# Layer 3's grouped self-attention: half units, outputs divided behind the values product, key sum on GpSimd

## The diff under test

The stage gets its own programs for the four engines. Each bank with two heads' scores (a half unit) is scored, reduced and exponentiated by itself; four such banks take turns. The mask is one matmul per bank, not one per head. The probabilities are transposed undivided. The inverse sums are spread over columns by GpSimd, transposed by TensorE, kept by VectorE, and VectorE multiplies the outputs (128 x 128 for each unit) by them as it moves them out of PSUM. The projection accumulates unit by unit, and the residual sum reads it from PSUM. GpSimd adds up the four key groups, the values' copy moves ahead of the queries' rotation, and the clearing of the output banks ahead of the first scores.

```diff
@@ -2325,24 +2325,184 @@
         s3 = {x: sem(f"F3_{x}") for x in ("selected", "q", "k", "t", "summed", "v", "v_done", "x2", "zeroed")}
         M3 = Mlp(28, 0, range(E3), 2, E3, QUERIES)
-        A3f = attention(HD, False, UNITS // 2)
         q3, k3 = q_all[:, 0:4 * P], k_all[:, :].rearrange("p (j k) -> p j k", j=4)
         WQ3, WK3, WV3, WO3 = 0, 8 * D, 10 * D, 10 * D + 32
-        def score3f(u, banks, nk):
-            for jp, o in enumerate(banks):
+        UNITS_F = 4
...
+        inverse_q = xc[:, 0:HALF].rearrange("p (u j d) -> p u j d", u=UNITS_F, j=4)
+        inverse_sb = xc[:, HALF:]
+        def half_scores(h):
+            return ps[:, h % 4, :].rearrange("p (s k) -> p s k", s=2)
+        def score3f(pe, h):
+            if h >= 4:
+                until(pe, sf["exped"], h - 3)
+            for s in range(2):
+                nc.tensor.matmul(half_scores(h)[:, s, :], q3[:, tile(h // 2)], k3[:, 2 * (h % 2) + s, :], start=(s == 0), stop=False,
+                                 skip_group_check=True)
+            nc.tensor.matmul(half_scores(h), identb[:, :], qmaskb[:, :].unsqueeze(1).broadcast_to([P, 2, S]), start=False, stop=True,
+                             skip_group_check=True).then_inc(sf["scored"].sem, 1)
+        def turn3f(pe, u):
+            until(pe, sf["exped"], 2 * u + 2)
+            for c in range(2):
+                if u:
+                    until(pe, sf[("moved_v", "moved_a")[c]], u)
+                for j in range(4):
+                    mm = nc.tensor.transpose(ps[:, 4 + c, tile(j)], prob3[u % 3][:, j, tile(c)], ident[:, :])
+                mm.then_inc(sf["turned"].sem, 1)
+        def out3f(u):
+            return ps[:, 6 + u % 2, tile(u)]
+        def wide3f(u):
+            return ps[:, 6 + u % 2, tile((u + 1) % 4)]
+        def widen3f(pe, u):
+            until(pe, sf["spread"], u + 1)
+            if u >= 2:
+                until(pe, sf["divided"], u - 1)
+            nc.tensor.transpose(wide3f(u), inverse_q[:, u, :, :].rearrange("p j d -> p (j d)"), ident[:, :]).then_inc(sf["widened"].sem, 1)
+        def weigh3f(pe, u):
+            until(pe, sf["moved_v"], u + 1)
+            until(pe, sf["moved_a"], u + 1)
+            until(pe, sf["widened_sb"], u + 1)
+            for c in range(2):
+                for j in range(4):
+                    mm = nc.tensor.matmul(out3f(u)[32 * j:32 * j + HD, :], v_all[:, c, j * HD:(j + 1) * HD],
+                                          probT[:, u % 2, c, tile(j)], start=(c == 0), stop=(c == 1), skip_group_check=True)
+            mm.then_inc(sf["weighed"].sem, 1)
+        def out_project3f(pe, u):
+            until(pe, sf["exped"], 5)
+            until(pe, sf["divided"], u + 1)
+            mm = nc.tensor.matmul(ps[:, 0, 0:P], w3f[:, WO3 + u * D:WO3 + (u + 1) * D], onorm[:, tile(u)], start=(u == 0),
+                                  stop=(u == UNITS_F - 1))
+            if u == UNITS_F - 1:
+                mm.then_inc(sf["outed"].sem, 1)
+        def self_attention_pe(pe):
+            for h in range(5):
+                score3f(pe, h)
+            turn3f(pe, 0)
+            score3f(pe, 5)
+            widen3f(pe, 0)
+            score3f(pe, 6)
+            turn3f(pe, 1)
+            weigh3f(pe, 0)
+            score3f(pe, 7)
+            widen3f(pe, 1)
+            turn3f(pe, 2)
+            weigh3f(pe, 1)
+            widen3f(pe, 2)
+            out_project3f(pe, 0)
+            turn3f(pe, 3)
+            weigh3f(pe, 2)
+            widen3f(pe, 3)
+            out_project3f(pe, 1)
+            weigh3f(pe, 3)
+            out_project3f(pe, 2)
+            out_project3f(pe, 3)
+        def self_attention_act(act):
+            def exps(h):
+                u = h // 2
+                until(act, sf["maxed"], h + 1)
+                if u == 3:
+                    until(act, sf["turned"], 2)
                 for s in range(2):
-                    nc.tensor.matmul(o[:, s, :], q3[:, tile(u)], k3[:, 2 * jp + s, :], start=True, stop=True)
-                    last = nc.tensor.matmul(o[:, s, :], identb[:, :], qmaskb[:, :], start=False, stop=True, skip_group_check=True)
-            return last
-        A3f.score, A3f.before_weigh = score3f, clear_outputs
-        A3f.value = lambda u, c, j: v_all[:, c, j * HD:(j + 1) * HD]
-        A3f.wo = lambda i: w3f[:, WO3 + i * D:WO3 + (i + 1) * D]
-        A3f.output = lambda g: att[:, qry]
+                    j = 2 * (h % 2) + s
+                    ins = nc.scalar.activation(prob3[u % 3][:, j, :], half_scores(h)[:, s, :], ACT.Exp, bias=negmax[:, u % 2, j:j + 1],
+                                               accum_out=sums[:, u, j:j + 1])
+                ins.then_inc(sf["exped"].sem, 1)
+            def move(u):
+                until(act, sf["turned"], 2 * u + 2)
+                if u >= 2:
+                    until(act, sf["weighed"], u - 1)
+                nc.scalar.copy(probT[:, u % 2, 1, :], ps[:, 5, :]).then_inc(sf["moved_a"].sem, 1)
+            for h in range(4):
+                exps(h)
+            move(0)
+            exps(4)
+            exps(5)
+            move(1)
+            exps(6)
+            exps(7)
+            move(2)
+            move(3)
+        def self_attention_dve(v):
+            def maxima(h):
+                until(v, sf["scored"], h + 1)
+                if h >= 4:
+                    until(v, sf["exped"], h - 3)
+                nc.vector.tensor_reduce(negmax[:, h // 2 % 2, 2 * (h % 2):2 * (h % 2) + 2], half_scores(h), X, ALU.max,
+                                        negate=True).then_inc(sf["maxed"].sem, 1)
+            def invert(u):
+                until(v, sf["exped"], 2 * u + 2)
+                nc.vector.reciprocal(rsum[:, u, 0:4], sums[:, u, 0:4]).then_inc(sf["inverted"].sem, 1)
+            def move(u):
+                until(v, sf["turned"], 2 * u + 1)
+                if u >= 2:
+                    until(v, sf["weighed"], u - 1)
+                nc.vector.tensor_copy(probT[:, u % 2, 0, :], ps[:, 4, :]).then_inc(sf["moved_v"].sem, 1)
+            def keep_wide(u):
+                until(v, sf["widened"], u + 1)
+                nc.vector.tensor_copy(inverse_sb[:, tile(u)], wide3f(u)).then_inc(sf["widened_sb"].sem, 1)
+            def divide(u):
+                until(v, sf["weighed"], u + 1)
+                until(v, sf["widened_sb"], u + 1)
+                nc.vector.tensor_tensor(onorm[:, tile(u)], out3f(u), inverse_sb[:, tile(u)], ALU.mult).then_inc(sf["divided"].sem, 1)
+            for h in range(4):
+                maxima(h)
+            invert(0)
+            maxima(4)
+            invert(1)
+            move(0)
+            maxima(5)
+            keep_wide(0)
+            maxima(6)
+            invert(2)
+            move(1)
+            maxima(7)
+            keep_wide(1)
+            divide(0)
+            move(2)
+            invert(3)
+            keep_wide(2)
+            divide(1)
+            move(3)
+            keep_wide(3)
+            divide(2)
+            divide(3)
+        def self_attention_pool(pool):
+            for j in range(4):
+                rows = slice(32 * j, 32 * j + 32)
+                if j == 0:
+                    pool.wait_ge(s3["t"], 2)
+                ins = nc.gpsimd.tensor_tensor(k3[rows, j, :], c_sb[rows, 0, 0:S], d_sb[rows, 0, 0:S], ALU.add)
+            ins.then_inc(sf["keyed"].sem, 1)
+            for u in range(UNITS_F):
+                until(pool, sf["inverted"], u + 1)
+                nc.gpsimd.tensor_copy(inverse_q[:, u, :, :], rsum[:, u, 0:4].unsqueeze(2).broadcast_to([P, 4, 32])).then_inc(sf["spread"].sem, 1)
         def l3_ffn_pe(pe):
             heated_norm_pe(pe, 10, xT, x_ready(7), 1, 2)
@@ -2361,10 +2521,12 @@
                     at = WQ3 + D * (4 * w + i)
                     mm = nc.tensor.matmul(ps[:, 2 * w, tile(i)], w3f[:, at:at + D], hT[:, qry], start=True, stop=True)
                 mm.then_inc(s3["q"], 1)
-            pe.wait_ge(s3["summed"], 2)
+            clear_outputs(pe)
+            until(pe, sf["keyed"], 1)
+            pe.wait_ge(s3["summed"], 1)
             pe.wait_ge(s3["v_done"], 1)
-            stream_pe(pe, A3f)
-            heat(7, 6)
+            self_attention_pe(pe)
+            heat(1, 6)
             heated_norm_pe(pe, 12, h1T, None, 7, 2, has_mean=False)
             logits_pe(pe, 12, E0 + E1 + E2, E3, r3["logits"])
             heat(7, 14)
@@ -2377,7 +2539,7 @@
         def l3_ffn_act(act):
             norm_act(act, 10, xT, None)
             norm_act(act, 11, h1T, norm_ready(10), has_mean=False, following=ACT.Exp)
-            stream_act(act, A3f)
+            self_attention_act(act)
             norm_act(act, 12, h1T, lambda e, i: e.wait_ge(s3["x2"], 1), has_mean=False, following=ACT.Exp)
             softmax_act(act, E3, r3["shifted"], r3["exped"], qry_ts)
             warm(act, ACT.Silu)
@@ -2400,12 +2562,8 @@
             for r in range(2):
                 v.wait_ge(s3["k"], r + 1)
```

(27 more changed lines are left out.)

## The program it belongs to

```python
def _L3_ffn_ref(x, ln1_w, ln2_w, wqkv, wo, gate_w, w13, w2):   # x: (4, 256, 128)
    NH, NKV, HD = 16, 4, 8
    h = _rmsnorm(x, ln1_w)
    qkv = jnp.einsum('bsh,oh->bso', h, wqkv)
    ...
    q = _apply_rope(q, cos, sin)
    k = _apply_rope(k, cos, sin)
    k = jnp.repeat(k, NH // NKV, axis=2)
    v = jnp.repeat(v, NH // NKV, axis=2)
    scores = jnp.einsum('bqhd,bkhd->bhqk', q, k) * HD ** (-0.5)
    scores = jnp.where(causal[None, None], scores, jnp.finfo(scores.dtype).min)
    probs = jax.nn.softmax(scores, axis=-1)
    attn = jnp.einsum('bhqk,bkhd->bqhd', probs, v).reshape(B, S, NH * HD)
    x = x + jnp.einsum('bso,ho->bsh', attn, wo)
    h = _rmsnorm(x, ln2_w).reshape(-1, HID)
    ...   # router and experts
```

## Baseline

| what | value |
|---|---|
| median of 3 runs | 695.22 us (694.88 to 699.07) |
| the profiled execution's own time | 690.75 us |
| its span on the slowest core (3); all cores | 689.0 us; 680.3 to 689.0 us |
| busy over the span: PE, DVE, ACT, POOL | 89%, 58%, 46%, 12% |
| second projection of the queries ends | 637.24 us |
| first score matmul starts (core 3) | 639.54 us |
| the last values product of the attention ends | 661.4 us |
| the sum with the residual starts (L2423) | 663.62 us |
| first matmul of norm 12 that needs it starts (L337) | 665.35 us |
| granted TensorE clock, 639.5 to 644.5 us | 0.66 |
| granted TensorE clock, 644.5 to 665.4 us | 1.00 |
| PE busy in 639.5 to 644.5, 644.5 to 651.3, 651.3 to 661.5 us | 4.96, 5.96, 7.10 us |

### Its profile

How to read it: one execution, slowest core, us unless ns; L and a number is a source line. 1 busy time by engine, 2 the same in 40 slices (tenths; PEclk the granted TensorE clock), 3 DMA queues, 4 the chain that set the end, 5 groups by cost and what they waited for, 6 DMA issues and landing times.

```text
span 689.0 us, 16689 instructions; the slowest of 8 cores (680.3 to 689.0 us)
## 1 busy us (share of the span) xinstructions
PE 614.1 (89%) x7033; PEld 417.7 (61%) x7033; DVE 398.8 (58%) x771; ACT 320.0 (46%) x966; POOL 80.2 (12%) x116
## 2 busy tenths in 40 slices
PE   9489999999999799999979998899978869998777
PEld 4146666444545567767657776768965537776536
DVE  4598734555533667676488889554154664433744
ACT  3246664222323867764587776431313623432441
POOL 3311110000001000010001001010006003320100
PEclk9799999999999999999999999989986999998999
DMA  7788606000201100000200000060031040005000
GB/s 202 187 192 245 210 3 244 2 0 0 104 0 35 30 2 1 2 2 2 62 1 2 2 2 2 3 244 2 1 117 33 0 126 19 4 4 184 1 1 5
DMA packets 34938, 39.24 MB, mean 57 GB/s; under 512 B 14256, under 2 KB 32560, under 8 KB 33968
## 3 DMA queue, kind: packets, MB, share of 16 engines
q1 hardware_dynamic: 34864, 38.17, 18.6%
HBM read 31.28 MB, written 4.78 MB: 52 GB/s over the span
## 4 chain that ended last, share of the span: by engine, by line
PE 73%; DVE 14%; ACT 5%; issue 4%; DMA 2%; POOL 1%; SPq 0%; DVEq 0%; ACTq 0%; POOLq 0%
PE ps L1368 7%; PE ps L1397 5%; PE ps L1352 4%; PE ps L1408 4%; PE ps L1168 4%; PE ps L1180 4%; PE ps L1169 4%; PE ps L380 2%; PE ps L806 2%; PE ps L313 2%; PE ps L2073 2%; PE ps L337 2%; PE ps L1717 2%; PE ps L1379 2%; PE ps L1696 2%
## 5 line engine op out<-in xcount | busy, mean ns | idle before, releaser
L1471 DVE TENSOR_REDUCE negmax<-ps 128x4 f32<-128x1024 f32 (+1 forms) x64 | 69.5, 1087 | 46.2 <-PE ps L1368 45.8
L1445 ACT ACTIVATE prob<-ps,negmax 128x256 f32<-128x256 f32 (+1 forms) x176 | 76.9, 460 | 24.0 <-DVE negmax L1471 23.9
L1197 ACT ACTIVATE prob<-ps 128x512 f32<-128x512 f32 (+1 forms) x36 | 19.8, 549 | 68.0 <-PE ps L1132 44.6
L1207 DVE TENSOR_TENSOR prob<-prob,ps 128x512 f32<-128x512 f32 (+1 forms) x36 | 22.6, 628 | 46.3 <-ACT prob L1197 46.1
L873 DVE TENSOR_REDUCE km<-ps 128x2 f32<-128x512 f32 x64 | 40.9, 686 | 9.7 <-PE ps L766 8.9
L380 PE MATMUL ps<-identb 128*128 128x512 bf16 x132 | 43.2, 446 | 0.0
L1517 POOL COPY probT<-rsum 128x1024 f32<-128x1024 f32 x16 | 16.7, 1041 | 201.5 <-DVE rsum L1503 201.5
L1445 ACT ACTIVATE km<-ps,negmax 128x256 f32<-128x256 f32 (+1 forms) x80 | 35.0, 463 | 10.2 <-DVE negmax L1471 10.1
L1445 ACT ACTIVATION_READ_ACCUMULATOR prob<-ps,negmax 128x1 f32 x176 | 38.2, 217 | 0.0
L1180 PE MATMUL ps<-prob,mA 128*128 128x512 f32 (+1 forms) x88 | 34.5, 489 | 3.3 <-DVE prob L1212 2.4
L1168 PE MATMUL ps<-hT,mA 128*128 128x512 f32 (+1 forms) x88 | 36.0, 491 | 1.0 <-DVE km L1108 0.6
(11 more groups left out here) (376 smaller groups left out, 1269.4 us busy)
## 6 DMA issues: line engine op xcount, KB each, us to landing
arena<-in_e SPq DMA_DIRECT2D x2, 4096.0 KB, 13.4
arena<-qkscratch SPq DMA_DIRECT2D x16, 256.0 KB, 4.9
qkscratch<-arena SPq DMA_DIRECT2D x16, 192.0 KB, 4.7
mA<-in_m SPq DMA_DIRECT2D x1, 3072.0 KB, 12.0
w<-in_w SPq DMA_DIRECT2D x1, 2240.0 KB, 18.4
mA<-v_all SPq DMA_DIRECT2D x32, 64.0 KB, 2.1
w<-in_relv SPq DMA_DIRECT2D x1, 2048.0 KB, 9.6
mA<-in_m SPq DMA_DIRECT2D x1, 1920.0 KB, 12.2
```

Source lines behind the costliest of these rows:

```text
L1445: last = nc.scalar.activation(A.probs(u)[:, nk * i:nk * i + nk], ps[:, 2 * (u % 2) + p, :].rearrange("p (s k) -> p s k", s=2)[:, s, 0:nk], ...
L1471: nc.vector.tensor_reduce(negmax[:, u % 2, :], s, X, ALU.max, negate=True).then_inc(A.maxed.sem, 1)
```

## Forecast, written ahead of the run

One chain was taken to set the end, with TensorE bounding the stage's middle. Savings of 5.3 us (start and middle) and 0.6 us (tail) summed to 5.9 us, giving 689.3 us, between 686.5 and 693.0.

## Timing with the edit

New time over old: 0.986, so faster.

| | before | changed |
|---|---|---|
| median of 4 runs each, us | 696.35 (694.88 to 699.07) | 688.23 (682.67 to 689.48) |
| ratio, 95% interval | | 0.986 (0.981 to 0.990) |
| profiled execution's own time, us | 690.75 | 688.42 |
| spans of the cores, us | 680.3 to 689.0 | 676.5 to 686.5 |

A forecast was written before the change was run, and what follows sets the result against it.

The forecast's parts named there:

- within 1%: Whole kernel: time within 1% of the time before, chance 0.66; faster by over 1% had 0.31, slower 0.03.
- The stage is bound by one chain: Whole stage: one chain sets the end, no slack shows behind it, so a microsecond saved is one saved at the end.
- Start: Ahead of the first score: four GpSimd key sums of 0.76 us each, first score near 638.9 instead of 639.54 us: 0.6 us.
- Middle: First score to projection's end: TensorE bounds it, ending near 658.0 instead of 663.3 us; 5.3 us saved with the earlier start.
- The allowance for waits: Middle of the stage: 1.5 us of waits added to TensorE's own work.
- Low clock: Middle of the stage: 0.9 us of low clock added, half of what the 0.66 clock cost before.
- Tail: Behind the projection: copy out and 1.28 us table load leave, six heating matmuls take 1.46 us; 2.08 becomes about 1.5 us.
- The slower case: Key sums: GpSimd takes 1.52 us per group (2.8 us), TensorE stays at low clock (some 10 us); about 702 us.

## Looking back

### Why the prediction was wrong

The forecast was 689.3 us (5.9 us saved from the 695.2 us then known), most likely within 1% of the time before. Measured were 688.2 us, 8.1 us saved, a ratio of 0.986 (0.981 to 0.990): faster by 1.4%, and beyond 1% for nearly the whole interval. The value lies in the forecast range of 686.5 to 693.0 us, but the call "within 1%" was wrong.

**The main cause of the outcome** is that TensorE's waits inside the stage are gone. From the first score to the last values product a core at full clock took 20.55 us before with 16.07 us of matmuls in them, and 16.44 us after with 16.10 us of matmuls. Over the eight cores the stretch fell from 21.25 to 16.44 us, the tail behind it from 3.94 to 2.09 us, and the whole stage from 31.13 to 24.62 us: 6.5 us. Putting whole units back into the changed kernel cost 2.88 us, putting the division back ahead of the transposes 2.49 us, each at full clock. With both put back and TensorE's new queue order kept, a core at full clock took 22.51 us, more than the 20.55 us before. So neither the clock nor the order alone is the cause; half units, the division behind the product and an order that has other work ready while probabilities are copied act together, and their single shares are not shown.

Step by step:

- *The stage is bound by one chain, and a microsecond saved there is one at the end*: right. Behind the stage nothing was given back; from norm 12 to the kernel's last sum it took 22.15 us before and 21.92 after.
- *Start, with GpSimd adding up the keys, 0.6 us saved*: too much. At full clock it was 0.29 us (5.63 to 5.34 us). GpSimd's four key sums took 0.72 us each, as estimated (0.76), but the query sum beside them grew from 0.69 us to 0.96 to 1.15 us, and that was the last wait. In the mean of the cores the start even lost 0.15 us: six cores, for three before, came into the stage at the low clock and took 6.2 us or more. In the experiments with the same start one to four cores did, so this count scatters and is not shown to be the change's doing.
- *Middle, first score to the end of the projection 19.1 us*: this is the step that failed, by its size. It had TensorE as the bound right and its work nearly right (16.7 us for the 16.98 us that PE was busy), but added 1.5 us of waits and 0.9 us of low clock. Measured were 17.40 us on all eight cores: 0.4 us of idle time and no low clock. On core 3, whose 23.7 us the forecast started from, 6.3 us went for 4.7 us forecast; in the mean of the cores 5.7 us. The allowance for the clock failed because the clock did not fall at all. The allowance for waits had no row behind it: in the new order TensorE waited once, 0.3 us for the last unit's widened inverse sums. Slack of the other engines does not explain that by itself, since with whole units put back ScalarE and VectorE were busy for 11.1 and 10.3 of 19.3 us and the 2.88 us came back.
- *Low clock, half of it kept*: none was left in the scores. With six matmuls put into the idle time ahead of the first score, the kernel before had no fall on any core (20.55 us on all eight, 0.7 us less in the mean). With the key sums and the clearing put back as before, TensorE idled for 2.3 us again, and four of eight cores took 18.56 us for 16.88 us; on one of them the granted clock was 0.66 over the first 5 us of the scores, a mean of its two levels of 1.2 and 2.4 GHz. "TensorE: Matmul & The Clock Gate" of the Trainium skill, under "What's actually happening", has the reduced clock as the state of rest, which activity lifts. By that rule the matmuls in the gap should keep the clock up, and the traces agree: 20.55 us on eight cores with them, on four without. Over the whole stage the clock counts for less: a core at full clock throughout went from 30.12 to 23.88 us, 6.24 of the 6.5 us, since more cores came in at the low clock after the change.
- *Tail, the copy and the table load off the chain, 0.6 us saved behind the projection*: 0.95 us (2.08 to 1.13 us). The six heating matmuls set it, as forecast, but they are in the queue right behind the projection's last matmul and overlap its end, so the norm came 1.13 us behind that and not 1.46. Seven of the eight projection passes were to leave the end of the chain; four of them stayed behind the last values product, as part of the 0.96 us to the end of the projection. With the whole projection, its copy and the table load put back behind the last product, the tail grew by 1.55 us.
- *From the sum to the class*: the stage gave 6.5 us for 5.9 forecast, with the start's miss against those of the middle and the tail, so the sum came out closer than its terms. With what follows the stage it was 6.7 us (53.28 to 46.54 us in the mean of the cores), 0.97% of 695.2 us, at the edge of the measured interval. The other 1.4 us of the medians' 8.1 us were found in no trace. The part ahead of the stage, the same instructions in every kernel here, ended at means between 629.8 and 633.5 us in the five traces that can be compared, so scatter there is large enough for it; that it is the reason is only argued. Putting two thirds on "within 1%" with an estimate of 0.85% took the line at 1% for firmer than it was.

The slower case that the prediction named, GpSimd at 1.52 us for each key group, did not come: a sum over 256 columns of 32 partitions took 0.72 us.

### What to carry to other kernels

When an engine's busy time in a stretch is well below the stretch (16.1 of 20.6 us here), add up its work and ask what order of its queue would leave no gap. Smaller units with more buffers in turn, a division moved to the smaller tensor behind the product, and a queue with other work between a transpose and the product that needs its copy closed 4.1 us together, with TensorE's busy time unchanged; the new queue with the other two undone was slower than before. Do not add a habitual allowance for waits: walk through the queue and name what each wait would be for. Here one of 0.3 us was left. For a change worth about 1%, measure the stage by positions on each core, where it repeats to 0.1 us at full clock, and not by the difference of two profiled spans.

### What the runs showed of the hardware

- A sum of two SBUF tensors (128x512, f32) on VectorE took 0.69 us alone and 0.96 to 1.15 us beside GpSimd's sums. On the one core where GpSimd had just ended it took 0.69 us in the same kernel, and with the key sums put back on VectorE 0.69 us again. "SBUF — State Buffer" of the Trainium skill, under "Who interferes with whom", says that a VectorE instruction with two inputs in SBUF contends with a GpSimd instruction that reads SBUF, while one with at most one such input, outside the 2-port modes, does not. The trace agrees on both: the rotation of the queries, with one input in PSUM, took 0.69 us beside GpSimd, and 0.69 us before.
- After 2.3 us of idle TensorE the granted clock did not fall in the idle time but 0.2 to 1.4 us into the scores behind it, on eight of ten cores that had been at full clock since the key projection and on none of six that had come in at the low clock. After 1.6 us or less of idle time it fell in the first scores on none of 29 cores at full clock.
- The two clearing matmuls of 512 columns cost nothing in the idle time ahead of the first score, and 0.44 us in the full queue of the scores.
